# The fp8 cast of the FFN's inner values on GpSimd instead of VectorE

### What is the reference?

```python
x = x + conv_ref(ln_c(x), ...)             # shifted 8x8 windows, 3 heads of 32, plus a 5x5 convolution of V
t = to_tokens(x)                           # 4 images x 65536 tokens x 96 channels
def qlinear(x, W, b):                      # q_mul: round to fp8 e5m2, q_acc: round to fp16
    y = q_acc(einsum('bsk,nk->bsn', q_mul(x), q_mul(W)))
    return q_acc(y + q_mul(b))
h = relu(qlinear(ln_t(t), W1, b1))         # 96 -> 384
t = t + qlinear(h, W2, b2)                 # 384 -> 96; q_mul(h) is the cast in question
```

### Which lines change?

The cast moves from the end of VectorE's work on `c3` to GpSimd, behind the making of `h8` and ahead of the residual addition of chunk `c4`. Its operands, its waits and the semaphore it raises stay as they were; GpSimd now waits for `s_z16` (relu done).

```diff
 (VectorE)
                         last.then_inc(s_z16, 1)
-                        dve.wait_ge(s_z16, c3 + 1)
-                        if c3 >= 2:
-                            dve.wait_ge(s_f2, c3 - 1)
-                        v.tensor_copy(z8[c3 % 2], y, saturate=False).then_inc(s_z8, 1)
 (GpSimd)
-                    c1, c4 = chunks(n)[1], chunks(n)[4]
+                    _, c1, _, c3, c4 = chunks(n)
...
+                    if c3 is not None:
+                        pool.wait_ge(s_z16, c3 + 1)
+                        if c3 >= 2:
+                            pool.wait_ge(s_f2, c3 - 1)
+                        gp.tensor_copy(z8[c3 % 2], y16[c3 % 2], saturate=False).then_inc(s_z8, 1)
                     if c4 is not None:
                         pool.wait_ge(s_o16b, c4 + 1)
                         gp.tensor_tensor(t_ring[c4 % T_RING], t_ring[c4 % T_RING], o16, ALU.add).then_inc(s_ob, 1)
```

### What did one profiled run look like?

The page is one execution under the profiler, slowest core; times in us unless marked ns, Lnnn a source line. Parts: engine busy times, 40 slices in busy tenths (PEclk is TensorE's granted clock), DMA queues, the critical chain, the costliest instruction groups (busy, mean ns, idle before and its releaser), DMA issues. The chain is left out here.

```text
span 1088.2 us, 34753 instructions; the slowest of 8 cores (1062.6 to 1088.2 us)
## 1 busy us (share of the span) xinstructions
PE 833.8 (77%) x13965; PEld 643.0 (59%) x13965; DVE 752.8 (69%) x2481; ACT 604.6 (56%) x1223; POOL 494.4 (45%) x451
## 2 busy tenths in 40 slices
PE   0775888888776588888877578888877667898875
PEld 0654766666555476666655466666655456666653
DVE  0282278999982157999986157899998014469997
ACT  0184057878652037878754037978754102678874
POOL 4151035666661025666664025566665100356675
PEclk9998789999976779999988789999985678879997
DMA  9535511112124711112113811112122460001111
GB/s 285 159 95 88 114 53 46 55 51 68 46 66 78 121 50 45 53 46 67 52 60 72 140 57 46 53 46 68 53 64 76 72 114 16 17 17 46 45 46 58
DMA packets 39011, 76.33 MB, mean 70 GB/s; under 512 B 6784, under 2 KB 35656, under 8 KB 36288
## 3 DMA queue, kind: packets, MB, share of 16 engines
q1 hardware_dynamic: 35649, 54.67, 19.1%
q10 hardware_dynamic: 3200, 19.40, 7.7%
HBM read 41.55 MB, written 12.58 MB: 50 GB/s over the span
## 5 line engine op out<-in xcount | busy, mean ns | idle before, releaser
L611 ACT ACTIVATE kept<-ps 64x256 f32<-64x256 f32 (+3 forms) x384 | 187.8, 489 | 244.4 <-issue 131.0
L611 ACT ACTIVATE area<-ps 128x384 f32<-128x384 f32 (+4 forms) x449 | 222.4, 551 | 169.0 <-PE ps L601 69.0
L950 POOL TENSOR_TENSOR small<-small,power 128x4 f32<-128x4 f32 (+3 forms) x109 | 142.2, 1305 | 104.5 <-DVE small L768 102.2
L853 DVE COPY v_own<-ps 128x476 f32<-128x476 f32 (+2 forms) x58 | 37.9, 657 | 183.1 <-PE ps L468 183.1
L980 POOL TENSOR_TENSOR area<-area 128x768 f32<-128x768 f32 x64 | 94.2, 1473 | 135.4 <-DVE area L888 135.4
L774 DVE TENSOR_SCALAR area<-kept,meanvar,small 128x96 f32<-128x96 f32 x315 | 130.3, 468 | 0.1
L931 DVE TENSOR_SCALAR area<-area,cols 128x512 f16<-128x512 f16 x192 | 122.4, 691 | 0.2 <-ACT area L611 0.2
L371 PE MATMUL ps<-wv_s,win 97*64 97x96 f32 x1428 | 94.1, 281 | 26.0 <-ACT win L611 23.6
L468 PE MATMUL ps<-area,conv_halo 64*64 64x68 f32 (+1 forms) x1536 | 66.6, 245 | 57.7 <-DMA area<-v_own 57.7
L1001 POOL TENSOR_TENSOR area<-area 128x384 f32<-128x384 f32 x64 | 58.5, 913 | 109.9 <-DVE area L939 109.9
L881 DVE TENSOR_TENSOR area<-ps,table 128x384 f32<-128x384 f32 x144 | 66.2, 506 | 52.3 <-PE ps L438 50.0
(11 more groups left out here) (73 smaller groups left out, 1624.8 us busy)
## 6 DMA issues: line engine op xcount, KB each, us to landing
kept<-in_xr SPq DMA_DIRECT2D x93, 192.0 KB, 2.4
area<-in_xw SPq DMA_DIRECT2D x64, 192.0 KB, 2.4
out<-area SPq DMA_DIRECT2D x64, 192.0 KB, 1.9
area<-v_own SPq DMA_DIRECT2D x48, 151.9 KB
area<-v_own ACTq DMA_DIRECT2D x48, 151.9 KB
conv_own<-in_own ACTq DMA_DIRECT2D x4, 1536.0 KB, 16.8
conv_halo<-in_halo ACTq DMA_DIRECT2D x4, 768.0 KB, 29.1
area<-v_own SPq DMA_DIRECT2D x64, 38.0 KB
```

Of the source, the lines that this page charges most:

```text
L611: return nc.scalar.activation(o, i, ACT.Copy, scale=scale)
L950: gp.tensor_tensor(small[:, k, 2, lo:hi], small[:, k, 1, lo:hi], power[:, lo:hi], ALU.pow).then_inc(s_rl, 1)
```

### What were the times without the change?

| what | value |
|---|---|
| measured time, median of 3 | 1086.23 us |
| profiled execution: its own time / span of its slowest core | 1090.0 / 1088.2 us |
| VectorE busy / GpSimd busy in the span | 752.8 / 494.4 us |
| 470 to 500 us (steps of band 1): TensorE, VectorE, ScalarE, GpSimd busy of 30 us | 26.70, 29.52, 24.22, 19.74 |
| 1010 to 1040 us (steps of the last band), the same | 26.32, 29.45, 25.56, 21.83 |
| 1040 to 1088 us (end of the last band), the same of 48 us | 30.37, 41.17, 27.61, 30.05 |

### What did the forecast say?

VectorE was taken to set the pace before and after: 0.87 us off each of 64 casts, 56 us at most, three quarters realised, 42 us, giving 1044 us, between 1032 and 1064 in 8 cases of 10.

### What happened to the run time?

Faster: a run takes 3.9% less time than it did.

The changed kernel takes 1043.45 us (median of 4 runs, 1039.47 to 1049.62), beside 1085.76 us of the kernel before in the same comparison: ratio 0.961, 95% interval 0.9557 to 0.9664. The profiled execution took 1049.62 us; its spans by core run from 1020.7 to 1047.8 us, with a mean of 1032.8 us (before 1076.0). The profiled execution is the slowest of the four, and the four differ by 10 us among themselves.

The account below looks back on a forecast made before the run.

Parts of the forecast that it names:

- VectorE stays the bound: Steps where the cast runs: VectorE's back-to-back rows set the pace, 10.41 us before and 9.54 us after the change.
- GpSimd's cast is free in the long steps: GpSimd's step, 6.96 us of own work plus the cast, comes to about 8.7 us, still below VectorE's 9.54.
- The cast on GpSimd takes about 1.7 us: GpSimd's added cast of 1536 elements per partition, estimated from a copy of 640 in 717 ns, 1.12 ns per element.
- the slip: GpSimd's subtraction of the maximum starts some 0.4 us later behind VectorE; 0.69 us of idle time after it absorbs this.
- The step loses 0.87 us: VectorE's row loses the time from the old cast to the next start; 64 casts give 56 us at most.
- Three quarters of 64 casts count: About three quarters of the at most 56 us is realised, 42 us, as VectorE waits at starts and ends of bands.
- In the last band GpSimd becomes nearly full: Last band, with shorter steps: GpSimd nearly full, given as one reason that only part of the 56 us is realised.
- The rival: GpSimd's cast costs 3.6 us, its step 10.6 us sets the pace, about 1098 us; slower by over 0.3%: chance 0.08.
- the forecast's sum for GpSimd: GpSimd's step counted as its own work, about 6.96 us without its waits for VectorE, plus the cast's time.

### Why was the prediction right, and where its steps missed?

The forecast was 1044 us (1032 to 1064); the measured time is 1043.45 us, with a ratio of 0.961 (0.9557 to 0.9664). The main cause is as forecast: in the steps of the first three bands the cast stood on the path, in VectorE's row of instructions, and the change takes it out. The step, from one bias addition to the next, fell from 10.42 to 9.45 us (means of eight). When a row maximum was put in the place of the old cast, VectorE's rows grew by 1.47 us and the step by 1.45. That the time came within 1 us of the forecast is luck: executions of the same kernel differ by 10 us, and two wrong terms of the sum met, as told below.

- **VectorE stays the bound, and GpSimd's cast is free in the long steps.** For the cast this held: VectorE is busy 29.59 of 30 us after the change, and with GpSimd's cast cut to 12 columns (0.26 us instead of 1.52) the step stayed at 9.42 us. But the forecast took VectorE's back-to-back rows for work of its own. For 2.1 us of each step, before and after, its normalising and relu rows are stretched to the end of GpSimd's additions. In that half of the step, from the LayerNorm's reciprocal standard deviation (rstd) to the making of the normalised input `h8` (483.35 to 487.92 us before, 485.22 to 489.84 after), it is GpSimd's four rows that follow each other without a wait for VectorE (0.08 us between the last two). By these rows the pace changes hands within a step, and the cast counted in full because it lay in VectorE's half. No run shortened GpSimd's rows to test this.
- **The cast on GpSimd takes about 1.7 us, by the rate of its copies.** It took 1.52 us. GpSimd's subtraction of the maximum starts right behind it, and the idle time behind the subtraction fell from 0.69 to 0.53 us: the slip was taken up there, as forecast, and smaller than the forecast 0.4 us.
- **The step loses 0.87 us, the distance from the old cast to the next start.** This term was too small: the step lost 0.97. Moving the cast also removed VectorE's wait for its own relu ahead of it. The next row starts 2.15 us after the relu where that wait stands (before, and with the wait put back ahead of an extra reduction) and 2.03 to 2.04 without it: 0.11 to 0.12 us.
- **Three quarters of 64 casts count.** By 0.87 us that was 42 us, and the medians differ by 42.3. By the true 0.97 it is 42.3 of 62 us, two thirds: the larger term and the smaller share met. The share was a guess. The first three bands gave 12 to 13 us each, the last 8.0, mean of the cores.
- **In the last band GpSimd becomes nearly full.** It does (it idles 0.4 of 8.2 us per step), but as the reason for the smaller gain in the long steps there this failed. They fell from 8.89 to 8.22 us, and with almost no cast on GpSimd, and 1.5 us of idle time there per step, they stayed at 8.21. VectorE waits 0.97 us per step for TensorE; the rows trace the step to a loop from the row maximum over GpSimd's subtraction, rstd and addition to the attention output to TensorE's transposes and scores, which holds no cast. No run took that loop apart. Where the last chunks drain, the reason holds: GpSimd is busy 28.49 of 30 us, and the last six steps of the band took 25.6 us (24.6 before the change) and 21.8 with the cast cut.
- **The rival: slower, if the cast took 3.6 us, since GpSimd would set the pace.** With the cast made twice, 3.0 us, the kernel was slower (ratio 1.0182) and the step 10.40 us, where the forecast's sum for GpSimd gives 6.96 + 3.0 = 9.96. GpSimd's subtraction, pushed later, held an 8-column addition of VectorE for 1.09 us instead of 0.17, and VectorE's next rows and GpSimd's rstd came behind it. So GpSimd did set the pace while it still idled 0.65 us per step, most of it in hand-overs from VectorE. The price that the forecast left out is thus who runs beside whom. What the cast adds to it in the changed kernel stays small by the order of the work: VectorE's bias addition (0.35 us) starts 0.14 us ahead of the cast, the cast runs beside the score addition and the row maximum, whose times did not change (1.01 and 0.95 us), and the subtraction ends 0.29 us before the addition that it would hold (483.22 + 1.47 = 484.69 against 484.98). With an extra reduction ahead of it, the bias addition fell behind the start of the cast and took 0.96 us.

### What carries over to other kernels?

When work moves from a full VectorE to GpSimd, count the time to the next instruction's start together with the engine's wait ahead of the moved one, and look at what VectorE runs in the new place: here reductions and additions with an operand in PSUM (TensorE's output memory) passed unharmed, while additions of two tensors in SBUF (the memory that the engines work in), and the relu and normalising rows with one, were held to the end of GpSimd's instruction. GpSimd's idle time alone does not say how much fits: 0.29 us lay between the end of its subtraction and the start of VectorE's next two-input row, and of a second cast's 1.47 us, 0.92 us reached the step. Nor does a full row of VectorE say that VectorE's work sets the pace: compare the ends of its long rows with the ends of GpSimd's. And an engine that looks nearly full need not set the step: cut its work and see whether the step moves.

### What did the hardware show unexpectedly?

- A wait between VectorE and GpSimd can stand inside the busy time of a row. Relu rows of 0.34 us took 0.95 and 0.98, with their ends 0.15 us behind a GpSimd addition, in the kernel before and in the changed one. An 8-column addition on VectorE took 1.09 us instead of 0.17 and ended 0.02 us behind GpSimd's subtraction; no idle time shows, and VectorE looks full.
- It goes both ways: with a cast on each engine, GpSimd's took 2.25 us instead of 1.52 and VectorE's bias addition 1.62 us instead of 0.35. The time rose to 1157.08 us, more than the 1085.76 us of the kernel that made the cast on VectorE alone.
- The same cast of 1536 values took 0.96 us on VectorE from one contiguous run and 1.74 us from three overlapping runs, in every step. No run shows what in this way of reading makes it slower.
